# A hybrid block on eight cores: the second attention projects the raw residual with centred weights, half by half, and takes the layer norm's root at its fp16 split

## The chip, the cores and the metric

One Trainium2 chip, eight cores, one program for all of them. Each core computes one image (two rows of the reference's batch view: 64 channels by 256 tokens). The metric is the device time in microseconds of the slowest core.

## The reference, cut to what matters

The input x is (8, 64, 16, 16). Per image of 64 channels and 256 tokens the block computes, in this order:

```
x1 = conv(groupnorm(x)) + x                  # masked 1x1 convolution
t0 = attention1(groupnorm(x1)) + x1          # one head, 256 tokens
t1 = attention2(layernorm(t0)) + t0          # 8 query heads, 4 key/value heads of 8, rotary, causal
t2 = mixture2(layernorm(t1)) + t1            # top 2 of 8 experts, hidden 256
t3 = attention3(layernorm(t2)) + t2          # one head, causal
t4 = mixture3(layernorm(layernorm(t3))) + t3
```

```
q = (h @ Wq.T) ...; k = (h @ Wk.T) ...; v = (h @ Wv.T)
q = q * cos + rotate_half(q) * sin           # rotate_half: (-second half, first half)
k = k * cos + rotate_half(k) * sin
scores = q k / sqrt(8) + causal;  out = softmax(scores) v @ Wo.T
layernorm(x) = (x - mean) / sqrt(var + 1e-5)
```

Only `attention2` and its surroundings are touched. Queries and keys are held as sums of fp16 parts (a high part and a rest), so that fp16 matmuls give scores close to fp32.

## The kernel before

The engines run one hand-written order of instructions each; semaphores join them. TensorE is PE, VectorE is DVE, ScalarE is ACT, GpSimd is POOL, the queue of the transfers is SP. Tokens are handled in two halves of 128, `h` 0 and 1. PSUM has eight banks, `bank(0)` to `bank(7)`, and most of the order follows from who holds which bank.

The stretch that the change touches, in the order of before:

1. In the group norm ahead of the first attention, PE multiplies `wv1` with `wo1` and a bias (L719, L720), then spins six matmuls on zeros (`keep_warm`, L252, key `second_norm`) until `xn1` is there (L725). `keep_warm` is used all over: matmuls of 512 columns on zeros that nobody reads.
2. The first attention ends with `single_values` (L401) and `single_residual` (L411), which write `T[0]`, the residual, half by half. DVE takes moments of each half (L282, L286, L291), POOL raises the variance to the power -1/2 (`ln_root`, L315, into `lrstd`), DVE scales both halves (`ln_scale`, L325, into `xn`), PE transposes (L334), DVE and ACT copy the result to `xT[0]` (L341, L343).
3. Meanwhile PE centres the first-layer weights of mixture 2 (`center_first`, L421: 65x512 matmuls, two in different column halves of the array for each bank) and ACT copies them out of PSUM (`centered_first`, L434). The same for mixture 3 (L427) follows later in the stretch.
4. PE projects queries and keys of both halves (L779, 96 columns each) and values (L782). DVE does the rotary part in four instructions over both halves (L1163 to L1167; two of them swap the halves of each head by reading PSUM in exchanged order), casts to fp16 (L1171) and takes the rests (L1173, L1174); ACT writes the other fp16 copies (L1039, L1040). PE transposes all of it (L814, L816), DVE and ACT copy (L1177, L1043).
5. Scores with queries in the partitions (L822 for half 0; L834 for half 1, two pairs of groups) only serve the row maxima: DVE reduces them (`largest`, L1182), writes each maximum as fp16 into four more rows of the queries (L1186, L1188), PE transposes the queries again (L842), DVE or ACT copies them (`QM`, L1046 for half 0, L1194 for half 1). Then PE forms the transposed scores with the maximum subtracted (L852, L883), ACT takes exponentials in three pieces (L1051), PE sums and weighs values with them (`weighted`, L859), DVE inverts (L1198) and multiplies (L1203), PE projects (`projected`, L872), DVE adds the residual (L1207), and the layer norm of mixture 2 starts. While PE waits it repeats causal masks (L789) or spins on zeros.
6. Mixture 2, half 0: `mix_hidden` (L469), `mix_logits` (L448), `mix_gelu` on ACT (L477), `mix_outputs` (L562), gates (L540), products (L573), fold (L579), residual (L587). Attention 3 and mixture 3 follow, interleaved in the same way; ACT changes between its tables for Exp and Gelu by dummy activations on `warm` (L1054, L1061, L1070, L1074, L1076).

The semaphore that lets PE overwrite a bank of centred weights is `s.w1`, which counts ACT's copies.

Of the kernel before, what the change touches and what calls it, by code (L numbers as in the profile page):

```python
# [33 lines left out]
ROW = 32  # L34
# [59 lines left out]
def build(nc, a, out):  # L94
    with ExitStack() as ctx:
# [5 lines left out]
        def bank(i):  # L101
            return PS[:, i, :]
# [70 lines left out]
        qk_c, qk_s, qk = (sb("b_" + x, [128, HALF, QK, HD]) for x in ("qk_c", "qk_s", "qk"))  # L173
# [43 lines left out]
        s.zeros = sem("zeros")  # L217
# [19 lines left out]
        n.xn, n.xT_ps = ([sem(f"ln_{name}{i}") for i in range(NORMS)] for name in ("xn", "xT_ps"))  # L237
        nth_norm = {(0, 0): 1, (0, 1): 2, (1, 0): 3, (1, 1): 4, (2, 0): 5, (3, 0): 6, (2, 1): 7, (3, 1): 8}
        n.xT = [list(sems(f"ln_xT{i}_", "0 1")) for i in range(NORMS)]
        b.qkv_ps, b.v_ps, b.v, b.c, b.turned, b.lo, b.copies, b.qT_ps = sems("b_", "qkv_ps v_ps v c turned lo copies qT_ps")  # L240
# [14 lines left out]
        def bounds_turn(pe):  # L255
            pe.wait_ge(s.wtop, BOUNDS)
            pe.transpose(bank(BOUND_BANK)[0:BOUNDS, 0:128], wtop[:, :], ident).then_inc(s.wtop_ps, 1)
# [157 lines left out]
        def center_first(pe, l, k, pairs):  # L415

            at = bank(k)
            if l == 0:
                for r in range(2):
# [3 lines left out]
            else:  # L423
                for p in pairs:
# [4 lines left out]
            if pairs[-1] == 1:  # L429
                last.then_inc(s.w1_ps, 1)  # L430

        def centered_first(act, l, k):
            act.wait_ge(s.w1_ps, 2 * l + k + 1)
# [159 lines left out]
        def par_px(x):  # L593
# [5 lines left out]
                "second_input": 2, "second_rows": 2, "first_maxima": 4, "second_maxima": 1, "first_sums": 3, "mixture_input": 1,  # L599
                "mixture_rows": 1, "projection": 1, "third_query": 1, "third_probabilities": 1, "third_values": 2, "third_products": 2,  # L600
                "third_scores": 2, "third_turned": 1}
# [30 lines left out]
        def _(gp):  # L632
# [29 lines left out]
            gp.tensor_copy(center[:, C - 1:C], ident[0:RAW, C:C + 1]).then_inc(s.center, 1)  # L662
            gp.wait_ge(s.gn2_var, 1)
# [36 lines left out]
        def _(pe):  # L700
# [19 lines left out]
            pe.matmul(bank(6)[:, 0:1], part("attn1", "wo1")[0:C, :], part("attn1", "bv1")[0:C, :], start=True, stop=True).then_inc(s.wvo_ps, 1)  # L720
            keep_warm(pe, 0, WARM["second_norm"])
# [41 lines left out]


            pe.wait_ge(s.center, 2)
            pe.wait_ge(ld.raw[0], 16)
            pe.wait_ge(ld.b1[0], 16)
# [656 lines left out]
```

## Time and profile before

| | |
|---|---|
| median of 3 runs | 79.28 us (79.24 to 79.46) |
| profiled execution, its own time | 79.75 us |
| span of its slowest core (core 2) | 77.8 us |
| busy: PE / PE weight loads / DVE / ACT / POOL | 69.1 / 44.8 / 41.1 / 33.5 / 16.0 us |
| PE busy with matmuls on zeros (L252) | 16.3 us in 51 matmuls |

The span runs from the first to the last instruction of a core; the profiled execution is 1.95 us longer than it. All times below are microseconds from the start of that span on core 2. A busy PE here includes matmuls that nobody reads, so its busy share is no measure of need.

### The profile page before, as it was taken

The numbers are of one execution on the slowest core, as the hardware profiler recorded it, in microseconds if no ns is written. First come the engines' busy times: TensorE is split into PE (matmuls) and PEld (weight loads), VectorE is DVE, ScalarE is ACT, GpSimd is POOL, SyncE is SP. The second block draws the span as 40 slices with busy tenths as digits, with TensorE's granted clock in tenths as the row PEclk, the third lists the DMA queues.
The fourth block names the chain that finished last, engine by engine and source line by source line (L and its number), as shares of the span: only waits on it lengthen the run. The fifth ranks groups of instructions, "written<-read, shape, count | busy, mean of one in ns | idle before, by whom it ended". The sixth has DMA issues, their size and how long they took to land.

```text
span 77.8 us, 1819 instructions; the slowest of 8 cores (76.1 to 77.8 us)
## 1 busy us (share of the span) xinstructions
PE 69.1 (89%) x701; PEld 44.8 (58%) x701; DVE 41.1 (53%) x165; ACT 33.5 (43%) x71; POOL 16.0 (21%) x47
## 2 busy tenths in 40 slices
PE   3995799998999999498999999999989989699980
PEld 1321444574526537257587888685677649488780
DVE  0007857345756589545575357435855756672350
ACT  4300006436163531589065435958226993165300
POOL 6606405704220000000205002200211501420000
PEclk9999999999999999999999999999999999999999
DMA  0899999200690000000000000000000000000001
GB/s 4 138 330 280 290 176 198 55 0 8 168 369 11 4 0 0 0 13 0 0 0 8 0 0 0 0 0 0 8 0 0 0 0 8 0 0 4 0 0 34
DMA packets 2104, 4.10 MB, mean 53 GB/s; under 512 B 656, under 2 KB 1200, under 8 KB 1968
## 3 DMA queue, kind: packets, MB, share of 16 engines
q1 hardware_dynamic: 1952, 3.86, 18.8%
q10 hardware_dynamic: 144, 0.13, 0.7%
q8 instruction: 5, 0.08, 0.4%
q14 instruction: 3, 0.02, 0.1%
HBM read 3.91 MB, written 0.07 MB: 51 GB/s over the span
## 4 chain that ended last, share of the span: by engine, by line
PE 59%; DVE 18%; DMA 7%; ACT 5%; POOL 4%; issue 4%; DVEq 0%
PE PS L469 12%; PE PS L562 8%; DMA Xg<-in_x_dram 7%; PE PS L252 6%; PE PS L579 5%; PE PS L540 4%; PE PS L859 3%; DVE b_top L1182 3%; PE PS L427 3%; PE PS L334 2%; POOL ln_rstd L315 2%; PE PS L710 2%; PE PS L401 2%; ACT L1074 2%; PE PS L789 2%
## 5 line engine op out<-in xcount | busy, mean ns | idle before, releaser
L252 PE MATMUL PS<-zeros 128*128 128x512 bf16 x51 | 16.3, 431 | 1.4 <-POOL zeros L634 1.3
L477 ACT ACTIVATE m_hid<-PS 128x512 f32<-128x512 f32 x16 | 9.4, 597 | 12.5 <-PE PS L469 12.1
L469 PE MATMUL PS<-ln_xT,w 64*128 64x128 f32 x128 | 11.0, 295 | 1.1 <-DVE ln_xT L341 0.6
L315 POOL TENSOR_TENSOR ln_rstd<-ln_var,nhalf 128x1 f32<-128x1 f32 x8 | 4.4, 552 | 34.5 <-DVE ln_var L291 25.0
L469 PEld LDWEIGHTS PS<-ln_xT,w 64*128 64x128 f32 x128 | 8.7, 187 | 3.1 <-issue 1.3
L562 PE MATMUL PS<-m_hid,w 128*64 128x128 f32 x128 | 9.8, 281 | 0.0
L252 PEld LDWEIGHTS PS<-zeros 128*128 128x128 bf16 x51 | 4.7, 107 | 8.4 <-issue 4.3
L562 PEld LDWEIGHTS PS<-m_hid,w 128*64 128x64 f32 x128 | 6.8, 136 | 1.5 <-issue 0.5
L573 DVE SCALAR_TENSOR_TENSOR m_tmp<-PS,pack_prep,m_gb 128x128 f32<-128x128 f32 x16 | 5.0, 345 | 3.0 <-ACT m_gb L547 2.6
L579 PE MATMUL PS<-pack_late,m_tmp 128*128 128x64 f32 x32 | 4.5, 279 | 0.0
L579 PEld LDWEIGHTS PS<-pack_late,m_tmp 128*128 128x128 f32 x32 | 4.0, 193 | 0.8 <-DVE m_tmp L573 0.5
L325 DVE TENSOR_SCALAR ln_x<-T,ln_mv,ln_rstd 128x128 f32<-128x128 f32 (+1 forms) x8 | 2.8, 345 | 3.1 <-POOL ln_rstd L315 2.9
L1051 ACT ACTIVATE b_P<-PS,score_scale 128x1024 f32<-128x1024 f32 x3 | 3.2, 1112 | 2.4 <-PE PS L852 1.3
L540 PE MATMUL PS<-pack_gn,m_gate 128*64 128x128 f32 x64 | 4.3, 276 | 0.0
L1182 DVE TENSOR_REDUCE b_top<-PS 128x8 f32<-128x1024 f32 (+1 forms) x2 | 3.5, 1760 | 0.8 <-PE PS L822 0.5
L1001 ACT ACTIVATE wvo<-PS 128x64 f32<-128x64 f32 x1 | 0.2, 223 | 8.6 <-PE PS L719 8.6
L341 DVE COPY ln_xT<-PS 128x128 f32<-128x128 f32 x7 | 2.0, 292 | 3.4 <-PE PS L334 3.4
L434 ACT ACTIVATE w<-PS 128x512 f32<-128x512 f32 x4 | 2.4, 592 | 3.4 <-PE PS L421 2.3
L547 ACT ACTIVATE m_gb<-PS 128x512 f32<-128x512 f32 x4 | 2.4, 598 | 3.3 <-PE PS L540 3.3
L1100 DVE BATCH_NORM_STATS2 stats<-Xg 128x6 f32<-128x512 f32 x1 | 0.7, 696 | 5.9 <-DMA Xg<-in_x_dram 5.9
L540 PEld LDWEIGHTS PS<-pack_gn,m_gate 128*64 128x64 f32 x64 | 3.5, 137 | 0.2
L510 POOL TENSOR_TENSOR m_ex<-euler,m_gap 128x1 f32<-128x1 f32 x4 | 2.2, 548 | 6.5 <-DVE m_gap L498 6.5
(201 smaller groups left out, 112.2 us busy)
## 6 DMA issues: line engine op xcount, KB each, us to landing
w1raw<-in_w_dram SPq DMA_DIRECT2D x2, 512.0 KB, 9.9
w<-in_w_dram SPq DMA_DIRECT2D x2, 512.0 KB, 5.3
pack_mask<-in_mask_dram SPq DMA_DIRECT2D x2, 256.0 KB, 5.5
Xg<-in_x_dram SPq DMA_DIRECT2D x1, 320.0 KB, 5.1
pack_attn<-in_attn_dram SPq DMA_DIRECT2D x1, 290.0 KB, 6.2
pack_attn<-in_attn_dram SPq DMA_DIRECT2D x1, 176.0 KB, 7.2
pack_late<-in_late_dram SPq DMA_DIRECT2D x1, 160.0 KB, 7.6
pack_conv<-in_conv_dram ACTq DMA_DIRECT2D x1, 130.0 KB, 5.3
```

Source lines behind the costliest of these rows:

```text
L252: pe.matmul(bank(at), zeros[:, 0:128], zeros[:, :], start=True, stop=True, skip_group_check=True)
L315: gp.tensor_tensor(lrstd[:, i, h:h + 1], lvar[:, i, h, 0:1], nhalf[:, 0:1], ALU.pow).then_inc(n.rstd, 1)
L325: dve.tensor_scalar(xn[i][:, h, :, 0:used], twice(T[i][:, h, 0:used]), mv[:, i, h, 0:1], lrstd[:, i, h:h + 1], ALU.subtract, ALU.mult).the ...
L434: act.activation(w1[l][:, 2 * k:2 * k + 2, :].rearrange("p a x -> p (a x)"), bank(k), ACT.Copy).then_inc(s.w1, 1)
L469: last = pe.matmul(bank(HID_BANK[k % 2] + r)[:, PX * c:PX * c + PX], w1[l][half_rows(r), p, 128 * c:128 * c + 128], xT[NORM[l]][half_rows( ...
L477: act.activation(mix[l].hid[:, h, p, :, :, :].rearrange("p r c x -> p r (c x)"), PS[:, at:at + 2, 0:CH * PX], ACT.Gelu)\
L540: last = pe.matmul(bank(HID_BANK[k % 2])[half_rows(r), PX * p:PX * p + PX], expert, ident, start=True, stop=True, skip_group_check=True)
L562: last = pe.matmul(y_at(h, p)[C * r:C * r + C, :], w2[l][:, e, c, :], mix[l].hid[:, h, p, r, c, :], start=(c == 0), stop=(c == CH - 1), sk ...
L573: dve.scalar_tensor_tensor(out=w.tmp[:, h, p, :], in0=y_at(h, p), scalar=bias, in1=w.gb[:, h, p, :], op0=ALU.add, op1=ALU.mult).then_inc(m ...
L579: last = pe.matmul(bank(SUM_BANK[h])[:, 0:C], mix[l].tmp[:, h, p, :], part("late", "fold"), start=(p == 0), stop=(p == EP - 1), skip_group ...
L1051: act.activation(P2[:, u, :, :, :].rearrange("p g r x -> p g (r x)"), PS[:, at:at + NKV, cols], ACT.Exp, scale=score_scale[:, 0:1])\
L1182: ch.step(dve.tensor_reduce(top2[:, h, :, :].rearrange("p r g -> p g r"), scores, AX.X, ALU.max))
```

## The change

- POOL makes `cmat` = identity - 1/64. PE multiplies it with the query, key and value weights into `bank(1)`: queries and keys, once more queries and keys with the two halves of each head exchanged, values. ACT copies the 64x224 result to `wqkv`. Projecting the raw residual with these weights gives the projection of the centred one, without the root.
- `ln_scale` and the doubled transpose of `xn[0]` go. PE transposes `T[0]` itself (`raw_turn`), as soon as each half is written; projections read 192 columns a half (`query_key`) and 32 (`value`).
- The rotary part is two DVE instructions a half (`rotated`), and the root comes in as a per-token scalar at the fp16 split (`high`, `query_low`, `key_low`) and at the copy of the values (`scaled_values`, ACT). The fp16 copies are now made from the high part, a half at a time (`high_copies`, ACT).
- Halves are staggered: `query_key_turn(0)`, scores of half 0, `query_key_turn(1)`. The order of the centred weights is (mixture, bank) (0,1), (0,0), (1,1), (1,0); the two column halves of (0,1) are issued apart, around `raw_turn(0)`.
- The maxima of half 1 are reduced in two pieces, groups 2 and 3 ahead of groups 0 and 1; between the pieces PE forms the transposed scores of half 0. `QM` of half 1 is copied by ACT, ahead of the second exponential, instead of DVE. The first sums and values of half 0 go ahead of the second transposed queries; `projected(0)` goes ahead of the second and third exponentials' matmuls; `ln_turn` of mixture 2 goes between them, and values of the third piece and `projected(1)` are threaded into `mix_hidden`.
- The `keep_warm` calls `second_input`, `second_rows`, `first_sums`, `mixture_input`, `mixture_rows` and `projection` go; `first_projection` (3) comes. The repeated masks `first_maxima` go from four rounds to one.
- Near the end ACT's Exp table load goes ahead of the value copy of attention 3, half 1, and the gates' copy ahead of the Gelu table load.

```diff
+            gp.tensor_scalar(cmat[:, :], ident[0:C, 0:C], -1.0 / C, None, ALU.add).then_inc(s.cmat, 1)
...
+            pe.matmul(bank(1)[0:C, 0:QK * HD], cmat[:, :], raw_qk, start=True, stop=True, skip_group_check=True)
+            for t in range(2):
+                pe.matmul(turned[:, :, t, :], cmat[:, :], raw_qk.rearrange("c (n t d) -> c n t d", t=2, d=HD // 2)[:, :, 1 - t, :],
+                          start=True, stop=True, skip_group_check=True)
+            pe.matmul(bank(1)[0:C, 2 * QK * HD:(2 * QK + NKV) * HD], cmat[:, :], part("attn1", "wqkv")[0:C, QK * HD:], start=True, stop=True,
+                      skip_group_check=True).then_inc(s.wqkv_ps, 1)
             keep_warm(pe, 0, WARM["second_norm"])
...
-            for k in range(2):
-                center_first(pe, 0, k, (0, 1))
-            keep_warm(pe, 4, WARM["second_input"])
-            for h in range(HALF):
-                ln_turn(pe, 0, h, (5, 4))
-            keep_warm(pe, 2, WARM["second_rows"])
...
+            def raw_turn(h):
+                pe.wait_ge(g1.t, h + 1)
+                pe.transpose(bank((4, 7)[h])[0:C, 0:PX], T[0][:, h, :], ident).then_inc(n.xT_ps[0], 1)
+            def query_key(h):
+                pe.wait_ge(n.xT[0][h], 1)
+                pe.matmul(bank((5, 2)[h])[:, 0:2 * QK * HD], xT[0][0:C, PX * h:PX * h + PX], wqkv[:, 0:2 * QK * HD],
+                          start=True, stop=True).then_inc(b.qk_ps, 1)
...
+            center_first(pe, 0, 1, (0,))
+            raw_turn(0)
+            center_first(pe, 0, 1, (1,))
+            raw_turn(1)
+            query_key(0)
+            pe.wait_ge(load["late"], 16)
+            pe.matmul(bank(4)[:, PX:PX + C], part("late", "wq3")[0:C, :], part("late", "wk3")[0:C, :], start=True, stop=True).then_inc(s.wqk3_ps, 1)
+            value(0)
+            query_key(1)
+            center_first(pe, 0, 0, (0, 1))
...
+            pe.wait_ge(b.c, 2)
+            query_key_turn(0)
             center_first(pe, 1, 1, (0,))
+            pe.wait_ge(b.kT, 1)
+            value(1)
             pe.wait_ge(b.qT, 1)
             for g in range(NKV):
...
             last.then_inc(b.s, 1)
             center_first(pe, 1, 1, (1,))
+            pe.wait_ge(b.v, HALF * PAR)
+            query_key_turn(1)
+            center_first(pe, 1, 0, (0, 1))
+            with_maxima(0, 4)
             pe.wait_ge(b.qT, 2)
+            pe.wait_ge(b.kT, 2)
+            second_scores((2, 3))
+            for g in range(1, NKV):
+                causal_mask(par_px(bank(4 + g)[:, 0:HW]), mask_nm)
             pe.wait_ge(b.qM[0], 1)
...
+            pe.wait_ge(s.w1, 4)
+            second_scores((0, 1))
+
+            pe.wait_ge(b.ex, 1)
+            weighted(bank(6), sums, 0, True, True).then_inc(b.den, 1)
+            weighted(bank(5), values(0), 0, True, True).then_inc(b.o, 1)
             with_maxima(1, 0)
...
             projected(0)
+            keep_warm(pe, 5, WARM["first_projection"])
             pe.wait_ge(b.ex, 2)
             weighted(bank(7), values(0), 1, True, False)
             weighted(bank(4), sums, 1, True, False)
+            ln_turn(pe, 1, 0, X_BANK[0])
             pe.wait_ge(b.ex, 3)
             weighted(bank(4), sums, 2, False, True).then_inc(b.den, 1)
-            weighted(bank(7), values(1), 2, False, True).then_inc(b.o, 1)
-            keep_warm(pe, 5, WARM["mixture_input"])
-            ln_turn(pe, 1, 0, X_BANK[0])
-            keep_warm(pe, 5, WARM["mixture_rows"])
             mix_hidden(pe, 0, 0, 0)
             mix_logits(pe, 0, 0)
             mix_hidden(pe, 0, 0, 1)
-            keep_warm(pe, 5, WARM["projection"])
+            weighted(bank(7), values(1), 2, False, True).then_inc(b.o, 1)
+            mix_hidden(pe, 0, 0, 2)
             projected(1)
-            mix_hidden(pe, 0, 0, 2)
```

ACT and DVE follow PE's order:

```diff
+            act.wait_ge(n.xT_ps[0], 2)
+            act.activation(xT[0][0:C, PX:HW], bank(7)[0:C, 0:PX], ACT.Copy).then_inc(n.xT[0][1], 1)
             act.wait_ge(s.wqk3_ps, 1)
+            act.activation(wqk3[:, :], bank(4)[:, PX:PX + C], ACT.Copy).then_inc(s.wqk3, 1)
+            centered_first(act, 0, 1)
+            scaled_values(0)
+            high_copies(0)
+            key_turned(0)
+            high_copies(1)
+            scaled_values(1)
+            centered_first(act, 0, 0)
             centered_first(act, 1, 1)
+            act.wait_ge(b.qT_ps, 3)
+            act.activation(QT[:, 1, :, :].rearrange("p r x -> p (r x)"), bank(2).bitcast(F16)[:, 0:HW], ACT.Copy).then_inc(b.qT, 1)
+            key_turned(1)
...
+            centered_first(act, 1, 0)
...
+                if u == 1:
+                    act.wait_ge(b.qM_ps, 2)
+                    act.activation(QM[:, 1, :, :].rearrange("p r x -> p (r x)"), bank(0).bitcast(F16)[:, 0:HW], ACT.Copy).then_inc(b.qM[1], 1)
...
+            dve.tensor_copy(xT[0][0:C, 0:PX], bank(4)[0:C, 0:PX]).then_inc(n.xT[0][0], 1)
...
+            rotated(0)
+            high(0)
+            query_low(0)
+            key_low(0)
+            rotated(1)
+            high(1)
+            key_low(1)
```

## Rows read from the trace of the kernel before

**Rows 1.** The cores' spans and granted clocks, two of eight.
```profile
core 2: 77.8 us, clock 0.998
core 3: 77.1 us, clock 1.000
```

**Rows 2.** The page: the granted clock in 40 slices, in tenths.
```profile
PEclk9999999999999999999999999999999999999999
```

**Rows 3.** The chain that ended last, in order of time: start, length, what.
```profile
19.81 0.30 DVE T L411
...
21.70 0.59 POOL ln_rstd L315
...
22.32 0.36 DVE ln_x L325
...
29.33 2.31 DVE b_top L1182
...
35.46 0.43 PE PS L872 x2
35.89 1.88 PE PS L859 x64
```

**Rows 4.** The timeline of core 2, PE, from 12 to 14.8: start, length, group.
```profile
12.08 1.47 PE L252 MATMUL PS<-zeros 128*128 128x512 bf16 x6
...
13.74 0.44 PE L725 MATMUL PS<-xn,pack_attn 64*64 64x128 f32 x4 [0.20 <-DVE xn L1137]
...
14.43 0.34 PE L733 MATMUL PS<-wvo,xn 64*128 64x64 f32 x4
```

**Rows 5.** The timeline of core 3, the same matmul.
```profile
13.02 0.44 PE L725 MATMUL PS<-xn,pack_attn 64*64 64x128 f32 x4
```

**Rows 6.** The timeline of core 2 from 20 to 27.
```profile
20.05 1.94 PE L421 MATMUL PS<-w1raw,center 65*64 65x512 f32 x8
...
24.01 0.26 DVE L1163 TENSOR_TENSOR b_qk_s<-PS,b_tabs 128x96 f32<-128x96 f32 x1 [1.05 <-PE PS L779]
...
24.35 0.35 DVE L1165 TENSOR_TENSOR b_qk_c<-PS,b_tabs 128x192 f32<-128x192 f32 x1
...
26.45 0.38 ACT L1043 ACTIVATE b_KT<-PS 128x256 f16<-128x256 f16 x1 [0.39 <-PE PS L816]
```

**Rows 7.** The timeline of core 2 from 27 to 44.
```profile
27.34 1.23 DVE L1182 TENSOR_REDUCE b_top<-PS 128x8 f32<-128x1024 f32 x1 [0.46 <-PE PS L822]
...
32.12 0.28 PE L842 MATMUL PS<-identh,b_QK 128*128 128x128 f16 x2 [0.98 <-DVE b_QK L1188]
...
33.46 2.12 ACT L1051 ACTIVATE b_P<-PS,score_scale 128x1024 f32<-128x1024 f32 x2 [1.09 <-PE PS L883]
...
41.04 0.66 PE L562 MATMUL PS<-m_hid,w 128*64 128x128 f32 x8
...
41.85 0.23 DVE L521 SCALAR_TENSOR_TENSOR m_gate<-pack_prep,m_idxf,m_second 128x8 f32<-128x8 f32 x1
...
43.74 0.33 PE L334 MATMUL PS<-pack_gn,ln_x 128*128 128x128 f32 x1
```

**Rows 8.** Groups of instructions from 19 to 42, forms apart: busy us, mean ns.
```profile
L434 ACT ACTIVATE w<-PS 128x512 f32<-128x512 f32 x4 | 2.4, 592 | 3.4 <-PE PS L421 2.3 <-PE PS L427 1.1
...
L1198 DVE RECIPROCAL b_R<-PS 128x128 f32<-128x128 f32 x2 | 1.9, 952 | 1.3 <-PE PS L859 1.3
```

**Rows 9.** The line L252 on core 2: its matmuls, ns min/median/max.
```profile
L252 PE MATMUL PS<-zeros x51: 377/379/634, 1.3 to 64.0; 128*128 128x512 bf16 x51
```

**Rows 10.** The timeline of core 2, ACT, from 63 to 69.
```profile
63.02 1.28 ACT L1076 ACT_TABLE_LOAD   x1
...
64.31 0.20 ACT L1076 ACTIVATE warm<-warm 128x1 f32<-128x1 f32 x1
...
65.86 0.60 ACT L547 ACTIVATE m_gb<-PS 128x512 f32<-128x512 f32 x1 [1.35 <-PE PS L540]
68.47 1.25 ACT L477 ACTIVATE m_hid<-PS 128x512 f32<-128x512 f32 x2 [2.01 <-PE PS L469]
```

More of the change, by code:

```diff
@@ L423, in center_first @@
             else:
-                for p in pairs:
+                for p in steps:
                     for r in range(2):
@@ L843, in with_maxima @@
                 last.then_inc(b.qM_ps, 1)
-            with_maxima(0, 4)
-            for _ in range(WARM["first_maxima"]):
-                for g in range(1, NKV):
-                    causal_mask(par_px(bank(4 + g)[:, 0:HW]), mask_nm)
-            pe.wait_ge(b.qM[0], 1)
-            causal_mask(par_px(bank(4)[:, 0:HW]), mask_nm)
-            for g in range(NKV):
-                last = pe.matmul(par_px(bank(4 + g)[:, 0:HW]), KT[rows(g), 0, :], QM[rows(g), 0, :, :],
-                                 start=False, stop=True, skip_group_check=True)
-            last.then_inc(b.st, 1)
             def weighted(to, lhs, u, start, stop):
@@ new lines, in _ @@
+            query_key(1)
+            center_first(pe, 0, 0, (0, 1))
+            pe.wait_ge(s.casts, 4)
+            pe.wait_ge(s.wqk3, 1)
+            pe.wait_ge(b.c, 1)
+            pe.wait_ge(b.v, PAR)
+            for g in range(NKV):
+                causal_mask(par_px(bank(4 + g)[:, 0:HW]), mask_mn)
+            pe.wait_ge(b.c, 2)
+            query_key_turn(0)
+            center_first(pe, 1, 1, (0,))
+            pe.wait_ge(b.kT, 1)
+            value(1)
+            pe.wait_ge(b.qT, 1)
@@ new lines, in _ @@
+            for g in range(NKV):
+                for r in range(PAR):
+                    last = pe.matmul(bank(4 + g)[:, PX * r:PX * r + PX], QT[rows(g), 0, r, :], KT[rows(g), 0, :],
+                                     start=False, stop=True, skip_group_check=True)
+            last.then_inc(b.s, 1)
+            center_first(pe, 1, 1, (1,))
+            pe.wait_ge(b.v, HALF * PAR)
+            query_key_turn(1)
+            center_first(pe, 1, 0, (0, 1))
+            with_maxima(0, 4)
+            pe.wait_ge(b.qT, 2)
@@ new lines, in _ @@
+            pe.wait_ge(b.kT, 2)
+            second_scores((2, 3))
+            for g in range(1, NKV):
+                causal_mask(par_px(bank(4 + g)[:, 0:HW]), mask_nm)
+            pe.wait_ge(b.qM[0], 1)
+            causal_mask(par_px(bank(4)[:, 0:HW]), mask_nm)
+            for g in range(NKV):
+                last = pe.matmul(par_px(bank(4 + g)[:, 0:HW]), KT[rows(g), 0, :], QM[rows(g), 0, :, :],
+                                 start=False, stop=True, skip_group_check=True)
+            last.then_inc(b.st, 1)
@@ L885, in _ @@
             last.then_inc(b.st, 1)
-            pe.wait_ge(b.ex, 1)
-            weighted(bank(6), sums, 0, True, True).then_inc(b.den, 1)
-            weighted(bank(5), values(0), 0, True, True).then_inc(b.o, 1)
-            keep_warm(pe, 4, WARM["first_sums"])
             projected(0)
+            keep_warm(pe, 5, WARM["first_projection"])
             pe.wait_ge(b.ex, 2)
@@ L1011, in _ @@
                     .then_inc(s.wtop, 1)
+            act.wait_ge(s.wqkv_ps, 1)
+            act.activation(wqkv[:, :], bank(1)[0:C, 0:(2 * QK + NKV) * HD], ACT.Copy).then_inc(s.wqkv, 1)
             for h in range(HALF):
```

201 lines of the change are left out of this document (95 added, 106 removed).

## The prediction

> **What bounds the kernel now.** I read the cores first: the slowest is core 2, at full clock [rows 1], and the page shows the granted clock at nine tenths or more in every slice [rows 2]. So this is the 2.4 GHz level throughout and no time is lost to the clock now. Then the chain of waits, in order [rows 3]. In the stretch of the change it goes: residual (19.81), a root on POOL (0.59), a scaling (0.36), transposes, projections, rotary part, scores; then the reduction of half 1's maxima (2.31 alone), the second exponential pair, the inverse, `projected(0)` at 35.46, then 64 matmuls of `weighted` in 1.88 that only start once that projection is out. DVE and PE take turns; ACT is on the chain hardly at all. From the timeline I take three dates of core 2 against which the change is measured: scores of half 0 reach DVE at 27.34, the last two exponentials start at 33.46, and PE starts the first `mix_outputs` at 41.04 [rows 7]. From there on the order of instructions is the same in both kernels, up to the tables near the end, so what stands at 41.04 goes through to the end if PE stays what is late. It is: after 41.04 PE is nearly without a gap until the second half's transpose at 43.74 [rows 7].
>
> **Part 1, the weights (a loss).** Four matmuls, eight instructions of 64 rows and 32 to 96 columns, go ahead of the six on zeros. The nearest row is L733, four instructions of 64 rows and columns in 0.34 [rows 4]; eight come to 0.55 to 0.75, I take 0.6. On core 2 the zeros run from 12.08 to 13.55, the last 0.17 of it a tail in which the next could start, and `xn1` lets PE go at 13.74. So 0.36 is slack and 0.25 is the loss. On core 3 PE starts the same matmul at 13.02 without having waited [rows 5], so there all 0.6 is a loss, but that core has 0.7 in hand [rows 1]. Bounds 0.2 to 0.75; I take 0.3. ACT's copy of 224 columns ends near 13.8, ahead of its key copies, and POOL's `cmat` lies in its wait for the group norm: nothing for either. Without that cover the copy would cost its 0.35.
>
> **Part 2, up to the scores of half 0.** On the old clock (without part 1), `T[0]` half 0 is there at 20.09. PE is in a 512-column `center_first`: eight instructions took 1.94, each shown as 0.592 [rows 6], so the two column halves ran over each other. Alone, one of them costs from half of a pair to a whole pair, 0.47 to 0.94. By the 0.592 shown, less a tail, two instructions follow each other at 0.43: I take 0.9, so splitting the pair costs PE 0.85. Then PE: raw_turn(0) at 20.95, second half of the pair, raw_turn(1) at 22.05, query_key(0) at 22.25 (0.35 plus tail), wqk3, value(0), query_key(1), the pair of bank 0 to 24.3, masks to 24.75. DVE beside it: the copy for xT, moments, then from 22.8 the two rotary instructions, the high part and two rests, at 0.35 for 192 columns [rows 6] and 0.2 to 0.26 for the narrower ones (0.26 for 96 [rows 6]): done at 24.1. Root and scaling, 0.95 together [rows 3], are off the path: POOL has the root at 22.9, DVE asks for it at 23.4. ACT beside it: 0.28 for xT, 0.23, a copy of 0.592 [rows 8], values 0.35, high copies 0.4: done at 24.67. So PE turns half 0 at 24.76. Copy of the keys on ACT to 25.5, of the queries on DVE to 25.4; PE has a center_first until 25.46 and value(1) until 25.7, scores to 26.0. DVE starts the maxima at 26.05 instead of 27.34: **1.3 gained** here.
>
> **Part 3, the maxima.** Largest(0) takes 1.23 [rows 7] and ends with its fp16 rows at 27.7. PE then has the second turn, a wait of 0.3 for ACT's copy of bank 0, 1.0 of centring, the transposed maxima, and only at 28.16 the scores of groups 2 and 3, out at 28.87. What is late there is ACT (its copies of two banks and QT(1), KT(1), to 28.13) and PE alike. DVE, which had been idle for 1.2, reduces the first piece from 28.93 to 30.1 (half of 2.31 [rows 3]), PE meanwhile forms the transposed scores of half 0 (29.5) and groups 0 and 1 (30.06), DVE ends at 31.74 instead of 32.07. So **1.0 of the 1.3 is given back**. The copy of QM by ACT costs 0.38 like its neighbour [rows 6]. The last exponentials can start at 33.2 instead of 33.46, 0.25 gained, and take 2.12 [rows 7], to 35.3.
>
> **Part 4, projection and mixture input.** The first exponential ends at 30.65, so sums and values of half 0 are out by 31.8, ahead of the second maxima, with DVE's inverse (0.952 [rows 8]) at 31.76 to 32.71. PE projects half 0 at 33.1 instead of 35.46 [rows 3], behind the transposed scores; three matmuls on zeros (0.64) and two `weighted` of 0.47 (64 in 1.88 make 0.47 a call [rows 3]) fit before 35.2. The norm's chain from there: residual, moments, root, scaling end at 35.5, transpose to 35.8. The sums of the last exponential end at 36.3. From here PE has only its own work: `mix_hidden` 0.6 three times, logits 0.15, values 0.47, projection 0.28, so `mix_outputs` starts at 39.0 instead of 41.04. Covered: the second inverse (36.5 to 37.4, product at 38.6, PE asks at 38.7), the Gelu table (ready 36.8, needed 37.1), the gates (out at 42.08 now [rows 7]; the steps to them start 1.3 earlier, with the second projection, and PE asks at 40.8). The three matmuls on zeros in this stretch that go are 0.64 of it. **2.0 gained** in all by this date; if the gates or the product slip by 0.3 they take the lead and 0.3 goes.
>
> **Part 5, the tables near the end.** Exp's load moves ahead of a 0.2 copy: 0.1 gained. The gates' copy, which waits for PE until 65.86 and ends at 66.46, now precedes the Gelu load: 66.5 to 67.8, dummy to 68.0, and the next Gelu is at 68.47 [rows 10]: nothing, with 0.5 in hand. The row has the dummy 1.29 behind the load's start, without a drain between. The Trainium skill (ScalarE: Activation LUTs, "What ACT_TABLE_LOAD costs") puts a switch at about 2.66 us, load and drain together; by that, as an estimate, this move would cost some 0.7. The row shows the load alone, so the sum stays.
>
> **The sum.** 2.0 + 0.1 - 0.3 = 1.8. The span goes from 77.8 to 76.0, the profiled execution from 79.75 to 77.95. That execution lies 0.47 above the median of the three runs, so the median goes from 79.28 to **77.5**. Bounds of the costs: part 1 0.2 to 0.75, the split pair 0.47 to 0.94 (PE at 39.0 doesn't feel it, the maxima do), ACT's queue up to 1.0 late, which moves the last exponentials to 36.3 and leaves 1.3.
>
> **The rivals.**
> *A, ACT and PE's order eat most of it.* ACT has work without a gap from 23.0 to 29.3 in my order, ten copies one behind the other, several of them small ones whose fixed cost no row shows at 32 columns. For it: 1.0 is given back at the maxima even as I count. If every copy is 0.1 to 0.2 dearer and the exponentials start at 34.2 to 35, the gain is 0.4 to 1.0: 78.3 to 78.9. Chance 0.15.
> *B, the gain is passed to another wait.* The projection of half 0 isn't what holds the mixture but the exponentials (33.46), which hardly move; then only their 0.25 counts, less 0.3 of part 1: 79.3, no change. Against it: from the end of the exponentials to the first `mix_outputs` PE takes 5.5 now, nearly all its own work, and in my order 3.7. Chance 0.06.
> *C, the clock falls.* The change takes out ten matmuls on zeros and nine repeated masks in this stretch and puts in three on zeros. Now PE waits 0.98 at 32.12 [rows 7] and the clock holds; in my order the longest waits are about 0.6 (before the first sums) and 0.5. If a fall came, PE's work would double: the first matmuls on zeros took 634 ns, the later ones 379 [rows 9]. In the 5 us behind the last exponential and the mixture that is 3 us more, 80.5; it decides against the change from about 2 us of PE work at 1.2 GHz, if the waits prove longer than the 0.98 borne now. Chance 0.11. The Trainium skill (TensorE: Matmul & The Clock Gate, "What's actually happening") says that the clock gate follows how busy PE has lately been, so matmuls on zeros keep it open; by that rule each removal is a risk, and it is this rival.
> *D, nothing is late where I think and more is gained* (centring halves at 0.47, ACT's copies under each other): 2.3 to 2.8 off, 76.5 to 77.0. Chance 0.06.
>
> **How the numbers follow.** My forecast, 77.0 to 78.3, has 0.62. With A and the nearer half of D the range is 76.8 to 79.0; beyond it lie B, C and the other half of D, 0.20. A change under 0.3% (0.24 us) can't be told from none by a measurement of this kernel. Faster: forecast, A, D: 0.83. Same: B 0.06. Slower: C 0.11.
>
> **What would show it.** In the profile after: L725 at about 14.0; DVE's first maxima at 26.3, the fp16 rows of the second at 32.0 (little gained), the last exponentials at 33.5, `projected(0)` near 33.4, the first `mix_outputs` near 39.3 on a granted clock still at nine tenths. An L725 at 14.4, a `mix_outputs` that waits for ACT or DVE, or a slice with a granted clock of five tenths would make it wrong.

## The result, and the profile after

The changed kernel takes 78.73 us (median of 6, 78.48 to 80.37) beside 79.31 (79.20 to 79.46): ratio 0.9912, interval 0.9893 to 0.9931, so 0.7 us less. Forecast were 77.5 and a range of 76.8 to 79.0. It became faster, and the time lies in the range, but the gain is 0.7 of a forecast 1.8. A ratio here leaves out executions over 1.5% above their kernel's fastest, in which a core's clock fell (those of e3_old_back and g4_one_reduce still hold some); the profiled execution after is one of those left out, by core 6.

The cores of the profile after, two of eight (spans, granted clocks):

```profile
core 0: 76.8 us, clock 1.000
...
core 6: 78.4 us, clock 0.975
```

Core 6 is the slowest, but for a reason of its own (below). Core 0 kept the clock throughout, and its residual of half 0 starts at 19.80, where core 2 before had 19.81 [rows 3]. So its dates can be read against those of before, and against my "old clock", as they stand. The timeline of core 0 after (start, length, group):

```profile
12.56 1.24 PE L253 MATMUL PS<-zeros 128*128 128x512 bf16 x5 [0.16 <-issue]
13.74 0.44 PE L745 MATMUL PS<-xn,pack_attn 64*64 64x128 f32 x4
...
20.05 1.07 PE L433 MATMUL PS<-w1raw,center 65*64 65x512 f32 x2
...
21.05 0.30 PE L786 MATMUL PS<-pack_gn,T 128*64 128x128 f32 x1
...
21.28 1.07 PE L433 MATMUL PS<-w1raw,center 65*64 65x512 f32 x2
...
22.51 0.59 PE L790 MATMUL PS<-wqkv_c,ln_xT 64*128 64x192 f32 x2
...
23.80 1.08 PE L433 MATMUL PS<-w1raw,center 65*64 65x512 f32 x4
...
26.10 0.41 PE L794 MATMUL PS<-wqkv_c,ln_xT 64*128 64x32 f32 x2
...
26.44 0.30 PE L874 MATMUL PS<-b_KT,b_QT 32*128 32x128 f16 x8
...
26.81 1.23 DVE L1236 TENSOR_REDUCE b_top<-PS 128x8 f32<-128x1024 f32 x1 [0.69 <-PE PS L874]
...
29.60 1.23 DVE L1236 TENSOR_REDUCE b_top<-PS 128x4 f32<-128x1024 f32 x1 [1.12 <-PE PS L820]
...
31.01 1.23 DVE L1236 TENSOR_REDUCE b_top<-PS 128x4 f32<-128x1024 f32 x1 [0.19 <-PE PS L820]
...
34.04 0.43 PE L847 MATMUL PS<-pack_attn,b_on 128*128 128x64 f32 x2
...
34.17 2.12 ACT L1087 ACTIVATE b_P<-PS,score_scale 128x1024 f32<-128x1024 f32 x2 [0.72 <-PE PS L906]
...
40.19 0.66 PE L574 MATMUL PS<-m_hid,w 128*64 128x128 f32 x8
```

Against [rows 7]: DVE's first maxima are 0.53 earlier (26.81 for 27.34), the last two exponentials **0.71 later** (34.17 for 33.46), `mix_outputs` 0.85 earlier (40.19 for 41.04). The front, which the change is named after, ends in a loss; the gain comes from behind the exponentials, where PE needs 6.0 us to `mix_outputs` instead of 7.6 (40.19 less 34.17, and 41.04 less 33.46).

On which core one looks matters less than it seems: from residual to any of these dates the cores agree within some 0.03 us. So the medians over the cores' timelines make a table fine enough for single edits. Columns: from xn1's scaling on DVE to the first projection; then from the residual's start to the first maxima, the last two exponentials, the first `mix_outputs` and the end of DVE's last instruction. A row with named cores leaves out those whose clock fell; where the last column has no ratio, it says how many executions kept the clock.

| kernel | norm | maxima | exponentials | mixture | end | ratio (95%) |
|---|---|---|---|---|---|---|
| before | 0.40 | 7.53 | 13.64 | 21.23 | 56.13 | 1 |
| after | 0.76 | 7.00 | 14.36 | 20.39 | 55.14 | 0.9912 (0.9893 to 0.9931) |
| e1_pair, cores 4 to 7 | 0.76 | 6.23 | 13.58 | 19.61 | 54.36 | none of 8 kept the clock |
| e2_norm3 | 0.40 | 7.00 | 14.36 | 20.39 | 55.14 | 0.9912 (0.9881 to 0.9943) |
| e3_old_back, cores 0 and 5 | 0.76 | 7.00 | 14.36 | 21.94 | 56.62 | 1.0223 (1.0201 to 1.0246) |
| e4_new_back | 0.42 | 7.52 | 14.17 | 21.17 | 56.15 | 0.9993 (0.9972 to 1.0015) |
| f1_pair_warm | 0.76 | 6.32 | 13.67 | 19.70 | 54.46 | 0.9860 (0.9833 to 0.9887) |
| f2_value_away, without core 4 | 0.76 | 6.86 | 14.04 | 20.07 | 54.82 | one of 6 kept the clock |
| f3_no_zeros | 0.76 | 7.00 | 14.36 | 20.39 | 55.15 | 0.9935 (0.9913 to 0.9956) |
| f5_copy_early | 0.76 | 7.00 | 14.18 | 20.21 | 54.96 | 0.9910 (0.9890 to 0.9930) |
| g1_pair_copy | 0.76 | 6.32 | 13.49 | 19.53 | 54.29 | 0.9840 (0.9813 to 0.9867) |
| g2_weights_later | 0.40 | 7.00 | 14.36 | 20.39 | 55.14 | 0.9898 (0.9871 to 0.9925) |
| g3_all | 0.40 | 6.32 | 13.50 | 19.53 | 54.28 | 0.9792 (0.9760 to 0.9824) |
| g4_one_reduce | 0.76 | 7.00 | 15.43 | 21.46 | 56.20 | 1.0145 (1.0093 to 1.0198) |
| h1_all_zeros | 0.40 | 6.32 | 13.49 | 19.52 | 54.27 | 0.9792 (0.9751 to 0.9833) |
| h2_away_zeros | 0.40 | 6.18 | 13.35 | 19.38 | 54.14 | 0.9779 (0.9739 to 0.9819) |

From the first two rows the change splits into -0.36 at the norm, +0.53 to the maxima, -1.25 from there to the exponentials, +1.56 to the mixture, +0.15 behind it: 0.63, beside the measured 0.7. The last term is the table order. Attention 3's exponentials (`a_P`) follow the first `mix_outputs` by 21.26 on core 0 after and by 21.41 on core 2 before (62.45 less 41.04), since ACT starts Exp's load ahead of the value copy. In the table, mixture to end is 34.90 and 34.98 in the two kernels with the old table order and 34.68 to 34.76 in all the others. The gates' copy is followed by Gelu's load, whose dummy ends 0.5 us before the next Gelu:

```profile
61.45 0.47 ACT L374 ACTIVATE a_P<-PS,a_nmx 128x256 f32<-128x256 f32 x1
...
65.48 1.28 ACT L1113 ACT_TABLE_LOAD   x1
66.78 0.20 ACT L1113 ACTIVATE warm<-warm 128x1 f32<-128x1 f32 x1
67.47 1.25 ACT L489 ACTIVATE m_hid<-PS 128x512 f32<-128x512 f32 x2 [0.49 <-PE PS L481]
```

### The profile page after: what moved, and what is told of

It is laid out like the page before. It is cut to its first block, busy times and chain, and to the rows that moved or that the text cites. A ratio compares the mean times of both kernels' runs of the same rounds, so it can differ in the third digit from the quotient of the medians.

```text
span 78.4 us, 1820 instructions; the slowest of 8 cores (76.0 to 78.4 us)
## 1 busy us (share of the span) xinstructions
PE 70.5 (90%) x689; PEld 45.5 (58%) x693; DVE 41.1 (52%) x165; ACT 34.7 (44%) x79; POOL 16.1 (21%) x48
## 4 chain that ended last, share of the span: by engine, by line
PE 63%; DMA 11%; DVE 10%; ACT 5%; issue 3%; POOL 2%; SPq 2%; DVEq 0%
PE PS L481 12%; DMA pack_attn<-in_attn_dram 11%; PE PS L574 8%; PE PS L253 5%; PE PS L591 4%; PE PS L433 4%; PE PS L552 4%; PE PS L439 3%; PE PS L798 2%; PE PS L403 2%; ACT m_hid L489 2%; PE PS L336 2%; POOL ln_rstd L317 2%; ACT L1109 2%; DVE b_top L1236 2%
## 5 line engine op out<-in xcount | busy, mean ns | idle before, releaser
L253 PE MATMUL PS<-zeros 128*128 128x512 bf16 x40 | 13.8, 475 | 1.7 <-POOL zeros L645 1.3
L1236 DVE TENSOR_REDUCE b_top<-PS 128x4 f32<-128x1024 f32 (+1 forms) x3 | 3.7, 1226 | 2.0 <-PE PS L820 1.3
L327 DVE TENSOR_SCALAR ln_x<-T,ln_mv,ln_rstd 128x126 f32<-128x126 f32 (+1 forms) x6 | 2.1, 346 | 2.6 <-POOL ln_rstd L317 2.5
L433 PE MATMUL PS<-w1raw,center 65*64 65x512 f32 x8 | 3.2, 618 | 0.0
```

The source lines that it names most:

```text
L253: pe.matmul(bank(at), zeros[:, 0:128], zeros[:, :], start=True, stop=True, skip_group_check=True)
L433: last = pe.matmul(at[C * r:C * r + C, :].rearrange("c (p x) -> c p x", p=2), center[:, :], experts, start=True, stop=True, skip_group_che ...
L1236: return ch.step(dve.tensor_reduce(top2[:, h, :, groups].rearrange("p r g -> p g r"), scores, AX.X, ALU.max))
```

## The experiments

### Front and back apart

**e3_old_back**, the changed kernel with PE's old order behind the transposed queries of half 1:

```diff
             pe.wait_ge(s.w1, 4)
             second_scores((0, 1))
-            pe.wait_ge(b.ex, 1)
-            weighted(bank(6), sums, 0, True, True).then_inc(b.den, 1)
-            weighted(bank(5), values(0), 0, True, True).then_inc(b.o, 1)
             with_maxima(1, 0)
...
-            projected(0)
-            keep_warm(pe, 5, WARM["first_projection"])
+            pe.wait_ge(b.ex, 1)
+            weighted(bank(6), sums, 0, True, True).then_inc(b.den, 1)
+            weighted(bank(5), values(0), 0, True, True).then_inc(b.o, 1)
+            keep_warm(pe, 4, 3)
+            projected(0)
```

(and from there as in before, up to `mix_hidden(0, 0, 2)`).

> The changed kernel, but PE's order from the transposed queries of half 1 to the first mix_outputs is that of the kernel before, with its matmuls on zeros (first_sums 3, mixture_input, mixture_rows, projection 1 each). Theory B (back): all of the gain comes from that order (from the last two exponentials to mix_outputs 6.0 us instead of 7.6), while everything in front of it costs time (weights 0.36, and 0.7 at the exponentials). Then this kernel is slower than the kernel before by 0.7 to 1.1 us. Rival F (front): the early residual is worth something in itself; then it is no slower than before.

Measured: ratio 1.0223, 1.8 us slower than before. On the two cores that kept the clock the end is 0.49 later behind the residual than before, with the norm's 0.36 that makes 0.85, inside Theory B's 0.7 to 1.1. The measured 1.8 is above them: the rest goes with the clock, on the other six. Core 6, stretches of 1.5 us (PE, PEld, DVE, ACT, POOL busy, then the granted clock):

```profile
30.00:31.50 1.50, 0.58 (x6) 0.12 (x4) 1.31 (x2) 1.11 (x1) 0.00 (x0) 1.00 0.02 5
31.50:33.00 1.50, 0.61 (x5) 0.32 (x5) 0.72 (x3) 0.33 (x1) 0.00 (x0) 1.00 0.00 0
33.00:34.50 1.50, 1.39 (x21) 0.74 (x25) 0.00 (x0) 0.46 (x2) 0.00 (x0) 0.55 0.06 11
```

Without the early sums PE has nothing to do while DVE reduces; core 5 shows the wait as 1.77 us, against 0.98 in before [rows 7]. Then the clock goes to its 1.2 GHz level, after the wait and under a busy PE.

**e4_new_back**, the kernel before with the new order behind its own front:

```diff
             with_maxima(1, 0)
-            for _ in range(WARM["second_maxima"]):
-                for g in range(1, NKV):
+            pe.wait_ge(b.ex, 1)
+            weighted(bank(6), sums, 0, True, True).then_inc(b.den, 1)
+            for g in range(1, NKV):
                     causal_mask(par_px(bank(g)[:, HW:]), mask_nm)
```

(then values of half 0 and `projected(0)` behind the transposed scores, and the rest as in the changed kernel).

> The kernel before, all of its front kept (layer norm scaled and transposed, both halves together, one reduction), with only the new order behind it: first sums of half 0 while PE waits for the transposed queries of half 1, then transposed scores, values, projected(0), three matmuls on zeros, weighted of the second piece, sums of the third, ln_turn, mix_hidden threaded with values and projected(1). Theory B: the back alone carries the gain. projected(0) starts near 34.5 instead of 35.46 (inverse from 33.1), ln_turn near 36.9, mix_outputs near 40.1 to 40.6 instead of 41.04; the time is 0.4 to 0.9 us below the kernel before. Rival F: projected(0) can't come early without the split maxima; within 0.2 of before.

Measured: 0.9993, nothing. Theory B missed here; rival F had the number. The last exponentials come at 14.17 instead of 13.64, since the sums that wait for the first exponential stand ahead of the scores they need; `mix_outputs` follows 7.0 us behind them, 0.6 better than before but not 6.0. By the traces, the new back needs the front's early first exponential (10.62 behind the residual instead of 11.44): then the sums fit ahead of the second maxima, while in e4_new_back PE sends them behind the transposed maxima and the scores start 0.53 later. No run moves that exponential alone. So neither half gains anything alone; together they gain 0.6.

**g4_one_reduce** undoes the split of the maxima:

```diff
-            dve.wait_ge(b.s, 2)
-            largest(1, slice(2, NKV), PS[:, 2:NKV, :].rearrange("p g (r x) -> p g r x", r=PAR))
             dve.wait_ge(b.s, 3)
-            largest(1, slice(0, 2), PS[:, 0:2, :].rearrange("p g (r x) -> p g r x", r=PAR))
+            largest(1, slice(0, NKV), PS[:, 0:NKV, :].rearrange("p g (r x) -> p g r x", r=PAR))
```

> The changed kernel with half 1's maxima taken in one reduction of 2048 columns behind all four groups' scores, as the kernel before did. PE's order is unchanged, with the transposed scores of half 0 between the two pairs. Theory M (the split reduction is what saves the late scores of half 1): the reduction starts at 31.0 instead of 29.6 on core 0 and takes 2.29 instead of 2.46 plus gaps, so the second maxima and the exponentials come 1.0 us later, and the time rises by 0.8 to 1.1 us. Rival: PE has the projection and the mixture to wait for anyway, so that less than 0.5 arrives. A wait of PE over 1.5 us ahead of the maxima may bring the clock down too.

Exponentials 1.07 later, end 1.06 later: Theory M's number. DVE's timeline on core 4:

```profile
31.20 2.29 DVE L1236 TENSOR_REDUCE b_top<-PS 128x8 f32<-128x2048 f32 x1 [2.54 <-PE PS L820]
```

DVE waits 2.54 us for PE, which is the price of putting transposed scores and a centring ahead of half 1's scores. The measured ratio, 1.0145 (1.15 us over before, 1.8 over after), holds some of the clock too: several cores stood at 0.974 to 0.976.

### The lone halves of a centring pair

**e1_pair**:

```diff
-            center_first(pe, 0, 1, (0,))
+            center_first(pe, 0, 1, (0, 1))
             raw_turn(0)
-            center_first(pe, 0, 1, (1,))
             raw_turn(1)
```

> The changed kernel with the two column halves of bank 1's centred weights issued together again, ahead of both raw_turns; nothing else. Theory S (split): a half alone holds PE as long as the pair did (in the changed kernel 1.0 us from one half's start to the next instruction), so the second half is pure loss. Then PE has the raw_turn of half 1 about 1.0 us earlier, query_key(0) waits only for DVE's copy and starts about 0.8 earlier, and from the residual to DVE's first maxima it is 6.2 to 6.4 us instead of 7.0, to the last two exponentials 13.6 instead of 14.36, and the time falls by 0.5 to 0.9 us. Rival theory Q (queues of ACT and DVE): the DVE and ACT chains hold the maxima, PE's order doesn't matter; then the first maxima stay at 6.8 to 7.0 and the time is within 0.2 of the changed kernel's.

On the four cores of the profile that kept the clock Theory S holds: 6.23, 13.58, end 0.78 earlier. The profile after says why, in its own rows above: two instructions of one column half take 1.07, four of both halves 1.08. But the kernel takes 84.07 us (median of 8, 83.43 to 84.78), since in each of the 8 executions two to seven cores lost the clock. Core 2 in stretches:

```profile
21.00:22.50 1.50, 1.23 (x9) 0.96 (x9) 1.16 (x7) 0.42 (x3) 0.63 (x2) 1.00 1.02 216
22.50:24.00 1.50, 1.50 (x8) 0.46 (x8) 1.36 (x7) 1.19 (x6) 0.43 (x1) 0.96 0.41 161
24.00:25.50 1.50, 1.50 (x9) 1.01 (x9) 1.05 (x5) 0.24 (x2) 0.00 (x0) 0.50 0.02 8
...
37.50:39.00 1.50, 1.42 (x14) 0.59 (x13) 0.62 (x3) 1.04 (x2) 0.00 (x0) 0.99 0.00 0
```

It falls near 24 us and is back near 37.5: 0.50 of full in between, which makes its span some 5 us longer than that of the four undisturbed cores (80.6 for 75.0 to 75.3). PE's busy share ahead of it is 1.23 and 1.5 of 1.5 us and gives no warning.

**f1_pair_warm** adds `keep_warm(pe, 6, 2)` behind `raw_turn(1)`, where PE waited 0.27 us for DVE's copy.

> As e1_pair (both column halves of bank 1's centred weights together, ahead of both raw_turns), with two matmuls of 512 columns on zeros behind the second raw_turn, where PE waited 0.27 us for DVE's copy. In e1_pair some cores kept the full clock and had the first maxima 6.2 us behind the residual instead of 7.0, but on others the granted clock went to half at about 23 us and stayed there for some 12 us. Theory Z (the zeros and the lone half carry the clock): with the wait filled no core falls, the first maxima come 6.3 to 6.5 us behind the residual and the time is 77.8 to 78.2 us. Rival: the fall in e1_pair comes from the whole stretch of narrow matmuls behind it, not from this wait; then cores fall again and the time is over 82 us.

Two matmuls on zeros, 0.09 us later at the maxima than e1_pair, and the clock held in 5 of 6 executions: ratio 0.9860, 78.50 us. The maxima are where Theory Z had them (6.32), and its clock held apart from the one execution; its 77.8 to 78.2 us was not reached. The two counts of falls come from different chips, so the chip is a rival to the zeros here; but f1's chip isn't one on which nothing falls, as f2_value_away, below, fell on it in 5 of 6.

### Hand-overs and ACT's queue

**f5_copy_early** moves one copy on ACT:

```diff
             high_copies(0)
+            centered_first(act, 0, 0)
             key_turned(0)
             high_copies(1)
             scaled_values(1)
-            centered_first(act, 0, 0)
             centered_first(act, 1, 1)
```

> The changed kernel with ACT's copy of bank 0's centred weights moved ahead of the first key copy, into the 1.0 us in which ACT waited for PE (24.6 to 25.6 on core 0). Theory A (ACT's queue is late at half 1's transposes): the queries' and keys' copies of half 1 come 0.3 us sooner, PE's centring of bank 0 starts 0.1 to 0.15 sooner, and the maxima of half 1 and the time move by 0.1 to 0.2 us. Theory O (PE holds it): half 1's scores follow PE's centring and the transposed maxima, nothing moves beyond 0.15.

The exponentials come 0.18 earlier and the end too, in the cores' dates, at the top of what Theory A gave. The time itself, 0.9910, can't show so little.

**f2_value_away** projects the values of half 1 early, into the bank of half 0's. PE then has no wait for ACT's key copy ahead of them and none for ACT's value copy ahead of the second transposes; ACT copies the values of both halves together, ahead of the high copies (not shown), and PE waits for them ahead of the first masks:

```diff
             query_key(1)
+            value(1)
             center_first(pe, 0, 0, (0, 1))
...
             pe.wait_ge(b.kT, 1)
-            value(1)
             pe.wait_ge(b.qT, 1)
...
-            pe.wait_ge(b.v, HALF * PAR)
             query_key_turn(1)
```

> The changed kernel with the values of half 1 projected right behind query_key(1), into the bank of half 0's values, so that PE no longer waits for ACT's key copy before them and for ACT's value copy before the second transposes; ACT copies both halves' values together. Theory H (hand-overs between PE and ACT make the front later than I reckoned): the first maxima start 0.2 to 0.4 us sooner (6.6 to 6.8 behind the residual), the last two exponentials 0.3 to 0.5 sooner, the time falls by 0.2 to 0.5 us. Rival O (occupation: PE's own work holds it): nothing moves, within 0.15 us. Rival: less waiting elsewhere, but a lower clock.

Maxima 0.14 earlier, exponentials 0.32 earlier: below and inside Theory H's ranges. As a kernel it is worthless, 83.52 us in the median, since cores lost the clock in 5 of 6 executions.

**g1_pair_copy** is f1_pair_warm with f5_copy_early.

> f1_pair_warm (pair together, two matmuls on zeros behind it) and f5_copy_early (ACT's copy of bank 0 in its idle time) together. Theory: the two remove different delays, 0.68 us at the first maxima and 0.18 at the second; together the end lies 54.2 to 54.4 us behind the residual and the time is 0.2 us under f1_pair_warm, 78.1 to 78.4. Rival: with less waiting spread through the stretch the clock falls on some cores, as in e1_pair, and the time is over 80.

The two add to the digit (13.67 less 0.18 is 13.49); 0.9840, 78.19 us; one execution of six at 80.58.

### The weights at the norm

**e2_norm3** sets `second_norm` from 6 to 3.

> The changed kernel with three instead of six matmuls on zeros after the centred attention weights are formed. Theory P (PE late at the norm): the four added weight matmuls push the six on zeros past the moment at which xn1 is ready, 0.36 us by the milestones of the cores; with three fewer (0.64 us) PE is early and the time falls by 0.3 to 0.4 us, more on cores whose attention weights arrive late. Rival: the zeros there keep the clock up; then a lower granted clock shows in the next stretch and nothing is gained, or the time rises. Rival: ACT's copy of 224 columns is what is late; then the first attention's keys wait for ACT and nothing is gained.

Theory P's 0.36 is there in the dates (0.40 for 0.76), and yet the median is 80.85. In four of seven executions cores fell, in one to a span of 88.7; in the profiled one two cores did, near 14 us. Core 2:

```profile
12.00:13.50 1.50, 1.28 (x13) 0.62 (x11) 1.03 (x4) 1.27 (x7) 1.25 (x2) 1.00 0.94 197
13.50:15.00 1.50, 1.50 (x14) 1.14 (x15) 0.35 (x1) 0.44 (x2) 1.37 (x4) 0.67 0.47 115
15.00:16.50 1.50, 1.50 (x5) 0.40 (x3) 0.28 (x1) 0.35 (x2) 0.00 (x0) 0.50 0.05 16
```

Core 7 of the same execution ran the same instructions within 0.03 us of core 2 from 9.3 to 13.9, and kept the clock. So neither PE's order nor its waits there settle whether a core falls.

The changed kernel itself does the same near the same place, on core 6 of its profile, whose residual comes at 21.45 and not at 19 to 20:

```profile
10.50:12.00 1.50, 0.71 (x6) 0.70 (x7) 0.73 (x4) 0.24 (x2) 0.74 (x2) 1.00 1.15 225
12.00:13.50 1.50, 1.34 (x11) 0.86 (x12) 1.19 (x3) 1.28 (x7) 1.37 (x4) 0.83 0.87 166
13.50:15.00 1.50, 1.50 (x7) 0.44 (x5) 0.00 (x0) 0.00 (x0) 0.49 (x3) 0.50 0.47 147
```

The first of these rows shows PE busy for 0.71 of 1.5 us: alone of the eight cores, this one waited 0.92 us for the transfer of the attention weights, just ahead of the matmuls in question.

**g2_weights_later** leaves the six zeros and moves the four weight matmuls into the place of three zeros behind the bound (L772 and its neighbours, 16.86 to 17.55 on core 5), where PE waits for DVE anyway:

```diff
-            (the four matmuls with cmat)
             keep_warm(pe, 0, WARM["second_norm"])
...
             bounds_spread(pe)
-            keep_warm(pe, 3, WARM["first_probabilities"])
+            (the four matmuls with cmat, into bank(2))
```

> The changed kernel with the four centring matmuls of the attention weights moved from ahead of the group norm's wait to the place of the three matmuls on zeros behind the bound's broadcast (PE waits there for DVE's power of two anyway), into bank 2, copied by ACT behind its base copy. All six matmuls on zeros ahead of xn1 stay. Theory P (the four weight matmuls cost 0.36 us where they stand): from xn1's scaling to the first projection it is 0.40 us again instead of 0.76, and the time falls by 0.3 to 0.4. Rival: the place is as tight, the residual comes later instead (ACT's copy ahead of its turn), no gain within 0.15. Rival: zeros were needed there for the clock; some cores fall.

The norm's distance is back at 0.40 and nothing else moves. The ratio, 0.9898 with an interval that overlaps after's, is a gain of 0.1 and not 0.3; but g3_all, which is g1_pair_copy with this edit, on the same chip, is 0.48% under g1_pair_copy, 0.38 us, with intervals that just overlap. So the 0.36 rests on the dates more than on the times. One execution of six went to 87.15 with one core at 0.854.

**g3_all** is g1 and g2 together.

> All three edits: pair together with two on zeros, early copy of bank 0, weights later. If the delays add and the clock holds: 0.36 + 0.68 + 0.18 off the changed kernel, 77.5 to 77.9 us. If the clock falls on some cores, over 80.

0.9792, undisturbed executions 77.6 to 78.1; in 2 of 8 one core fell (at 20 us in the profiled one) and took the time to over 85.

### Zeros where PE waits

**f3_no_zeros** sets `first_projection` from 3 to 0.

> The changed kernel without its three matmuls on zeros behind projected(0), the only ones left between the first attention and attention 3. They stand where PE waits for the second exponential, so they cost nothing. Theory Z: they carry the clock there; without them cores fall to half the clock behind 35 us and the time rises by 1 us or more. Rival: nothing changes (within 0.15 us), as PE's waits there are under 1 us.

Nothing: the dates are the changed kernel's, no core fell in six executions. Theory Z was wrong for this place. (The ratio, 0.9935, is 0.2 us above after's with overlapping intervals.)

**h1_all_zeros** is g3_all with one zero matmul behind the moved weights and `first_turned` 3 instead of 1:

> g3_all with three more matmuls on zeros in PE's waits of the first attention: one behind the moved weight matmuls and two more behind the turn of the probabilities (room 0.49 and 0.3 us). In g3_all a core fell to half the clock at 20 us in two of eight executions, behind the stretch in which zeros had made place for the weights. Theory Z: zeros there carry the clock; no execution falls and the time is that of g3_all's undisturbed ones, 77.6 to 78.1 us. Rival: falls come as often as in g3_all (one in four) or more, so these zeros aren't what matters.

No fall in six executions, 77.62 us (77.55 to 78.00), ratio 0.9792. The three cost 0.06 in front of the residual (6.18 from xn1 to the residual instead of 6.12). Of the clock this shows little: with one execution in four falling, as in g3_all, six without a fall would still come with a chance of 0.18.

**h2_away_zeros** has f2's early values instead of f5's early copy.

> As h1_all_zeros, but with the values of half 1 right behind query_key(1) as in f2_value_away, instead of the early copy of bank 0. Theory H (hand-overs): the first maxima start 6.1 to 6.2 us behind the residual instead of 6.32, the last two exponentials at 13.2 to 13.4 instead of 13.5, the end 0.1 to 0.2 earlier than in h1_all_zeros. Theory O (occupation by PE's own work): the first maxima don't move and the end isn't earlier. For the clock: f2_value_away fell on some core in five of six executions; with zeros ahead it falls less if Theory Z holds and as often if it is the narrow stretch behind the residual that lowers it.

0.14 earlier at maxima, exponentials and end, as Theory H gave, no fall in six executions where f2 had five. h2_away_zeros also differs from f2_value_away by the pair, the moved weights and the three zeros that these replace, so that the count isn't the added zeros' alone. It takes 77.59 us (77.33 to 77.85), ratio 0.9779 (0.9739 to 0.9819). It beats both kernels, the changed one by 1.3%. Its slowest core, with `mix_outputs` 1.5 us ahead of core 0 after:

```profile
core 4: 75.3 us, clock 1.000
```
```profile
32.63 2.12 ACT L1087 ACTIVATE b_P<-PS,score_scale 128x1024 f32<-128x1024 f32 x2 [0.72 <-PE PS L906]
```
```profile
38.66 0.55 PE L573 MATMUL PS<-m_hid,w 128*64 128x128 f32 x6
```

## Why the prediction was wrong in size

Of the forecast 1.8 the dates show 0.63. Of the 1.17 between them Part 2 has 0.77, Part 3 some 0.2, Part 4 0.19, Part 1 0.06; Part 5 came 0.05 better.

**Part 1, the weights** (0.3 lost): 0.36 by the dates. The place and the price were right (the eight instructions hold PE from 11.71 to 12.34 on core 0, 0.63 for the 0.6 taken); the slack came to some 0.28 instead of 0.36.

**Part 2, up to the scores of half 0** (1.3 gained): 0.53. This is the step that failed: a gain of 1.3 up to the scores of half 0, where the runs show 0.53. My order was the real one; my dates weren't. Reckoned and found on core 0: raw_turn(0) 20.95 and 21.05; query_key(0) 22.25 and 22.51; first rotary instruction 22.8 and 23.14; the rests of half 0 done 24.1 and 24.57; its transposes 24.76 and 25.15; values of half 1 25.5 and 26.10; scores 25.7 and 26.44; maxima 26.05 and 26.81. No single step is wrong by more than some 0.2. I took the low end again and again (a pair 0.94, it is 1.0; a lone half 0.9, it is 1.0; rests on DVE 0.2, they take 0.24 to 0.28), and I let an engine start 0.03 after the one it waited for, where PE starts value(1) 0.19 after ACT's key copy. A dozen such steps in one chain came to 0.76. The hand-over at value(1) and its likes are 0.14 of it (h2 against h1, f2 against after); how the other 0.6 divides between durations and latencies is read from the dates and not shown by a run. That a lone half costs nearly what a pair does was in my sum, and is shown: 0.77 at the maxima (e1). That this is as large as the missing 0.76 is chance: my dates had it in already. What I didn't draw from it is that the edit should not be made.

**Part 3, the maxima** (1.0 given back): 1.25 given back, so that the net at the exponentials is -0.72 instead of +0.25. The mechanism was as described: DVE idle for 1.12 ahead of the first piece, two reductions of 1.23 (I had 2.31 halved) and a gap of 0.19 between them; the longer reductions and the gap, less 0.1 by which the first piece came sooner behind the first maxima than I reckoned (2.79 for 2.88), are the 0.2 that I had too little. ACT's queue, of which rival A spoke, is 0.18 of the 1.25 (f5). The split reduction is worth 1.07 to this order (g4).

**Part 4, projection and mixture** (1.75 from the exponentials on): 1.56. `mix_outputs` follows the exponentials' start by 6.03, I had 5.8. By e4 it doesn't come without the front, and the traces point to the early first exponential.

**Part 5** (0.1): 0.15. The load took 1.28 and the dummy followed, ahead of a Gelu that waited for PE. By the Trainium skill (ScalarE: Activation LUTs, "What ACT_TABLE_LOAD costs") the switch would have been about 2.66 us, load and drain, and late; here the dummy starts 1.30 behind the load's start (65.48 and 66.78), and no such drain shows.

**The rivals.** The time is in A's span (78.3 to 78.9, chance 0.15), though ACT is the smaller part of its cause. C, the clock, I had put at the wrong place and for the wrong reason: I looked for it where the change removes zeros from PE's waits and compared the longest waits. f3 shows that zeros there don't matter. But it exists at the norm: one execution in six lost a core to it, behind the four narrow matmuls that now stand ahead of the zeros. That they are its cause is not shown. They are new, and no execution of before fell; but the core that fell had also waited 0.92 us for a transfer, and f3 and f5, with the same norm, didn't fall in twelve executions. The clock also decides what the next steps bring: of the edits that speed the front up, e1, e2 and f2 lost far more to it than they gained. B and D didn't come.

## What to carry to other kernels

A chain of a dozen hand-overs should be reckoned with the start-to-start distances of the same pair of engines in the trace, not with one engine's length plus nothing: small optimism of 0.06 a step ate four tenths of the forecast. The two column halves of these 65x512 matmuls took one unit of time together; splitting them around another instruction bought an early start with a whole unit. And an edit that shortens PE's work must be judged on every core's granted clock in several executions; before giving it up, try some matmuls on zeros in waits near by.

## What the runs showed of the hardware

- Two 65x512 fp32 matmul instructions in one column half take 1.07 us, four in both halves 1.08.
- The granted clock can go to half under a PE that the profile shows as busy all the time: on core 2 of e1_pair it fell near 24 us, with 1.50 of 1.50 us busy ahead, and on core 4 of f2_value_away it was 0.64 between 22.5 and 24, with PE busy for 1.50 of 1.50 in every stretch from 18. In e1_pair it stayed at 0.50 for some 13 us.
- Cores that run the same program differ in it, on one die too (of cores 0 to 3 in e2_norm3's profile core 2 alone fell), and even where their instructions lie within 0.03 us of each other (there cores 2 and 7).
- What PE did before these falls was fp32 matmuls, many of them narrow. Zeros in waits ahead of the place went with fewer falls: 8 of 8 executions to 1 of 6 with two (e1, f1), 2 of 8 to none of 6 with three (g3, h1), 5 of 6 to none of 6 with five and other edits (f2, h2). Each of these pairs ran on different chips, and the second may be chance. Which property of the matmuls counts stays open. The Trainium skill (TensorE: Matmul & The Clock Gate, "What's actually happening") ties the gate to how busy PE has been; these counts go that way, but the busy share of the profile didn't foretell the falls.
- DVE's reduction of 128x1024 took 1.23 us and that of 128x2048 2.29, so that splitting one costs 0.17 plus the gap.
